# A separate, pair-contiguous DRAM tensor for the sums that wait for the gate, loaded back two units at a time

## What was changed

The part that waits for the gate is no longer kept in `out` but in a new DRAM tensor `parts` of 14 x 128 x 2048 float32 values. In it two consecutive units lie side by side in each partition's row, so that the 1 MB of a pair is one contiguous piece and a partition's row is 8 KB; in `out` a unit's row is 4 KB and the rows lie 64 KB apart. The stores and the accumulating DMAs still go unit by unit (`part_of`). The loads back take a pair at a time (`load_pair`) into four buffers of two units: both halves of `t2`, of `t8` and of `t4`, and the two neighbouring slices 1 and 2 of `logs`, for which `quad`, `third` and `line` change places in `logs`. Because `t4` is now filled as a whole, the product that was held in its first half (`first_late`) is held in the PSUM region `second`, and the small matmuls of the gate go to the region `fourth`. The final stores to `out` are as before.

```diff
--- before.py
+++ after.py
@@ -79,6 +79,9 @@
         out_unit = out.rearrange("(f c) (n r) w -> f n c (r w)", f=2, r=ROWS)
 
 
+        parts = nc.dram_tensor("parts", (LATE // 2, CH, 2 * UNIT), F32).ap()
+
+
 
         big = sb("big", [128, H * (C + 1)])
         t2 = sb("t2", [W, 2 * ROWS, CH])
@@ -91,9 +94,9 @@
         h_half = big[:, 0:H * C].rearrange("w (f r c) -> w f r c", f=2, c=CH)
         h_tile = big[:, 0:H * C].rearrange("w (f t x) -> w f t x", f=2, t=TILES)
         slot = big[:, 0:H * C].rearrange("c (u x) -> c u x", u=UNITS)
-        quad = [logs[:, k, :] for k in (0, 1)]
-        line = [logs[:, k, :] for k in (2, 3, 4)]
-        third = logs[:, 5, :]
+        quad = [logs[:, k, :] for k in (1, 0)]
+        third = logs[:, 2, :]
+        line = [logs[:, k, :] for k in (3, 4, 5)]
         simi = [logs[:, k, :] for k in (6, 7)]
         norm = [logs[:, k, :] for k in (8, 9, 10, 11)]
 
@@ -197,9 +200,15 @@
         bn_logs = sem("bn_logs")
 
 
-        back = [ring[:, ROWS * a:ROWS * (a + 1), :].rearrange("p r c -> p (r c)")
-                for ring, a in ((t2, 0), (t2, 1), (t8, 0), (t8, 1), (t4, 1))] + [third, quad[0]]
-        loaded = [sem(f"loaded{k}") for k in range(len(back))]
+
+        back_pair = [ring[:, :, :].rearrange("p r c -> p (r c)") for ring in (t2, t8, t4)
+                     ] + [logs[:, 1:3, :].rearrange("p k x -> p (k x)")]
+        PAIRS = len(back_pair)
+        loaded = [sem(f"loaded{k}") for k in range(PAIRS)]
+
+        def part_of(u):
+
+            return parts[u // 2, :, (u % 2) * UNIT:(u % 2 + 1) * UNIT]
 
         def of(u):
 
@@ -274,33 +283,32 @@
 
             for u in range(LATE):
                 sp.wait_ge(ut_ready, u + 1)
-                sp.dma_start(out_unit[u // CHUNKS, u % CHUNKS], slot[:, u, :]).then_inc(ut_stored[u % UT_RING], 16)
-
-            def load_back(u):
-
-                sp.wait_ge(p_summed[u % NORM_RING], 16 * (u // NORM_RING + 1))
-                sp.dma_start(back[u % len(back)], out_unit[u // CHUNKS, u % CHUNKS]).then_inc(loaded[u % len(back)], 16)
+                sp.dma_start(part_of(u), slot[:, u, :]).then_inc(ut_stored[u % UT_RING], 16)
+
+            def load_pair(p):
+
+                u = 2 * p
+                for v in (u, u + 1):
+                    sp.wait_ge(p_summed[v % NORM_RING], 16 * (v // NORM_RING + 1))
+                sp.dma_start(back_pair[p % PAIRS], parts[p]).then_inc(loaded[p % PAIRS], 16)
 
             sp.wait_ge(logged[0], UNITS)
             sp.wait_ge(t4_ready, 2 * BLOCKS)
-            for u in range(2):
-                load_back(u)
+            load_pair(0)
             sp.wait_ge(boxed[3], UNITS)
             sp.wait_ge(boxed[2], UNITS)
-            for u in range(2, 5):
-                load_back(u)
+            load_pair(1)
+            load_pair(2)
             for u in range(LATE):
                 sp.wait_ge(added, u + 1)
                 sp.dma_start(out_unit[u // CHUNKS, u % CHUNKS], slot[:, u, :]).then_inc(out_stored, 16)
-
-                if u == 0:
+                if u == 1:
+
                     sp.wait_ge(curve_ready, UNITS)
-                    load_back(5)
-                if u == 2:
                     sp.wait_ge(rest_summed[0], 16 * CHUNKS)
-                    load_back(6)
-                if u + len(back) < LATE:
-                    load_back(u + len(back))
+                    load_pair(PAIRS - 1)
+                if u % 2 and u // 2 + PAIRS < LATE // 2:
+                    load_pair(u // 2 + PAIRS)
             for k in range(UNITS - LATE):
                 u = LATE_ORDER[k]
                 sp.wait_ge(late_ready, k + 1)
@@ -440,7 +448,7 @@
 
                 pool.wait_ge(product_ready, y + 1)
                 pool.wait_ge(ut_stored[y % UT_RING], 16 * (y // UT_RING + 1))
-                g.dma_start(out_unit[y // CHUNKS, y % CHUNKS], norm[y % NORM_RING], accum_op=ALU.add
+                g.dma_start(part_of(y), norm[y % NORM_RING], accum_op=ALU.add
                             ).then_inc(p_summed[y % NORM_RING], 16)
 
             for i in range(UNITS):
@@ -633,11 +641,11 @@
 
             pe.wait_ge(sums_ready, 1)
             for h in range(2):
-                ins = t.matmul(second[0:HIDDEN, 0:1], w1s[:, h, :], gate[:, h:h + 1], start=(h == 0), stop=(h == 1))
+                ins = t.matmul(fourth[0:HIDDEN, 0:1], w1s[:, h, :], gate[:, h:h + 1], start=(h == 0), stop=(h == 1))
             ins.then_inc(hidden_ps, 1)
             pe.wait_ge(hidden_ready, 1)
             for h in range(2):
-                ins = t.matmul(second[:, 512 + h:513 + h], w2s[:, h * CH:(h + 1) * CH], hid[:, 2:3], start=True, stop=True)
+                ins = t.matmul(fourth[:, 512 + h:513 + h], w2s[:, h * CH:(h + 1) * CH], hid[:, 2:3], start=True, stop=True)
             ins.then_inc(gate_ps, 1)
 
         @block.scalar
@@ -1140,12 +1148,12 @@
 
             def gate_hidden():
                 dve.wait_ge(hidden_ps, 1)
-                d.tensor_scalar(hid[:, 2:3], second[0:HIDDEN, 0:1], hid[:, 1:2], 0.0, ALU.add, ALU.max
+                d.tensor_scalar(hid[:, 2:3], fourth[0:HIDDEN, 0:1], hid[:, 1:2], 0.0, ALU.add, ALU.max
                                 ).then_inc(hidden_ready, 1)
 
             def gate_argument():
                 dve.wait_ge(gate_ps, 1)
-                done(d.scalar_tensor_tensor(gate[:, 2:4], second[:, 512:514], -1.0, gate[:, 6:8], ALU.mult, ALU.add))
+                done(d.scalar_tensor_tensor(gate[:, 2:4], fourth[:, 512:514], -1.0, gate[:, 6:8], ALU.mult, ALU.add))
                 wait_own()
                 d.tensor_scalar(gate[:, 2:4], gate[:, 2:4], EXP_MAX, None, ALU.min).then_inc(gate_arg, 1)
 
@@ -1159,11 +1167,12 @@
                 dve.wait_ge(gate_ready, 1)
                 done(d.tensor_scalar(cols(ACC), cols(NE), -1.0, 1.0, ALU.mult, ALU.add))
 
-            first_late = t4[:, 0:ROWS, :].rearrange("p r c -> p (r c)")
+
+            first_late = second[:, :]
 
             def held(y, made):
 
-                dve.wait_ge(boxed[2], UNITS - 1)
+                dve.wait_ge(logged[1], UNITS)
                 dve.wait_ge(dve_done, made)
                 d.scalar_tensor_tensor(first_late, simi[y % SIMI_RING], -1.0, slot[:, y, :], ALU.add, ALU.mult
                                        ).then_inc(tail_done, 1)
@@ -1204,8 +1213,10 @@
             def add_stored(u):
 
                 dve.wait_ge(gated_by_act, u + 1)
-                dve.wait_ge(loaded[u % len(back)], 16 * (u // len(back) + 1))
-                d.tensor_tensor(slot[:, u, :], slot[:, u, :], back[u % len(back)], ALU.add).then_inc(added, 1)
+                p = u // 2
+                dve.wait_ge(loaded[p % PAIRS], 16 * (p // PAIRS + 1))
+                stored = back_pair[p % PAIRS][:, (u % 2) * UNIT:(u % 2 + 1) * UNIT]
+                d.tensor_tensor(slot[:, u, :], slot[:, u, :], stored, ALU.add).then_inc(added, 1)
 
             def later_minus_earlier(u):
 
```

## The computation

```python
x = x + (gamma0 * softmax-attention over channels (_gn(x)) + _gn(x))      # layer 0: x + _L0_conv_ref(_gn(x))
x = x + _L1_conv_ref(_gn(x), w1, b1, w2, b2, gamma, beta, moving_mean, moving_var)

def _L1_conv_ref(x, w1, b1, w2, b2, gamma, beta, moving_mean, moving_var):
    ...
    x = (x - xmin) / (xmax - xmin + EPS)
    measures = jnp.stack([_box_sum(x, k) for k in SCALES], axis=-1)      # boxes of 2, 4, 8, 16
    log_r = jnp.log(jnp.asarray(SCALES, jnp.float32))
    log_m = jnp.log(measures + EPS)
    lr_c = log_r - log_r.mean()
    alphas = jnp.einsum('bhwcs,s->bhwc', log_m, lr_c) / jnp.sum(lr_c ** 2)
    squeeze = alphas.mean(axis=(1, 2))
    excite = jax.nn.sigmoid(jax.nn.relu(squeeze @ w1 + b1) @ w2 + b2)    # the gate: needs every pixel
    ...
    alpha_norm = (alphas - moving_mean) / jnp.sqrt(moving_var + BN_EPS) * gamma + beta
    x = x * excite[:, None, None, :]
    return sim * jax.nn.sigmoid(alpha_norm) + (1.0 - sim) * x
```

## Where the time went without the edit

| | before |
|---|---|
| median of 3 runs | 762.16 us (761.16 to 805.92) |
| the profiled execution's own time | 763.41 us |
| its span, slowest core | 761.3 us (cores 753.4 to 761.3) |
| VectorE busy | 571.3 us (75%) |
| TensorE busy | 566.9 us (74%) |
| ScalarE busy | 473.4 us (62%) |
| GpSimd busy | 304.6 us (40%) |
| DMA, SyncE's queue | 78.98 MB, 31.8% of 16 engines |
| DMA, GpSimd's queue | 47.19 MB, 34.3% of 16 engines |

### One profiled run, no edit

The page is one execution under the profiler, slowest core; times in us unless marked ns, Lnnn a source line. Parts: engine busy times, 40 slices in busy tenths (PEclk is TensorE's granted clock), DMA queues, the critical chain, the costliest instruction groups (busy, mean ns, idle before and its releaser), DMA issues. The chain is left out here.

```text
span 761.3 us, 10350 instructions; the slowest of 8 cores (753.4 to 761.3 us)
## 1 busy us (share of the span) xinstructions
PE 566.9 (74%) x4027; PEld 529.8 (70%) x4027; DVE 571.3 (75%) x731; ACT 473.4 (62%) x498; POOL 304.6 (40%) x251
## 2 busy tenths in 40 slices
PE   7999999999999787787877877878878788500000
PEld 6999888888899787677777866867768788500000
DVE  0000068777777789999999999999999999999731
ACT  0000020000005899999999979999999999895900
POOL 2000001500004756767667467677676676210000
PEclk9999999999999999999999999999999999955555
DMA  7899003444400666768777676678686775999997
GB/s 204 256 271 315 7 1 111 165 139 145 160 1 29 143 135 136 172 136 171 162 142 171 139 141 151 144 152 178 136 173 139 156 142 106 221 278 324 325 330 299
DMA packets 46545, 127.63 MB, mean 168 GB/s; under 512 B 5248, under 2 KB 21664, under 8 KB 44448
## 3 DMA queue, kind: packets, MB, share of 16 engines
q0 software_dynamic: 12960, 47.19, 34.3%
q1 hardware_dynamic: 32736, 78.98, 31.8%
q10 hardware_dynamic: 800, 0.79, 0.4%
HBM read 48.31 MB, written 46.14 MB: 124 GB/s over the span
## 5 line engine op out<-in xcount | busy, mean ns | idle before, releaser
L574 PE MATMUL region<-band,t 128*128 128x128 f32 x2504 | 316.2, 283 | 82.8 <-POOL t L412 23.7
L574 PEld LDWEIGHTS region<-band,t 128*128 128x128 f32 x2504 | 299.0, 197 | 95.9 <-issue 44.1
L705 ACT ACTIVATE logs<-region 128x1024 f32<-128x1024 f32 x64 | 63.0, 1048 | 118.3 <-PE region L589 113.3
L541 PE MATMUL region<-logs 128*128 128x256 f32 x512 | 112.4, 383 | 0.0
L541 PEld LDWEIGHTS region<-logs 128*128 128x128 f32 x512 | 98.4, 192 | 13.7
L483 PE MATMUL region<-big 128*128 128x257 f32 x256 | 78.4, 388 | 3.0 <-DMA big<-in_xw 3.0
L705 ACT ACTIVATE region<-region 128x1024 f32<-128x1024 f32 x64 | 67.1, 1048 | 12.2 <-PE region L574 12.2
L424 POOL TENSOR_TENSOR logs<-logs 128x1024 f32<-128x1024 f32 x32 | 65.1, 2036 | 21.6 <-DVE logs L1238 21.5
L1116 DVE TENSOR_TENSOR logs<-logs 128x1024 f32<-128x1024 f32 x32 | 48.5, 1516 | 17.6 <-ACT logs L752 17.6
L430 POOL DMA_DIRECT2D logs<-logs x31 | 27.4, 883 | 81.7 <-ACT logs L717 81.4
L1026 DVE CUSTOM_DVE_ANT_0 big<-region,logs 128x512 f32<-128x512 f32 x61 | 42.1, 690 | 22.3 <-PE region L541 22.3
(11 more groups left out here) (195 smaller groups left out, 1077.5 us busy)
## 6 DMA issues: line engine op xcount, KB each, us to landing
logs<-logs POOLq DMA_DIRECT2D x62, 512.0 KB, 4.8
out<-big SPq DMA_DIRECT2D x60, 512.0 KB, 8.4
logs<-in_xc SPq DMA_DIRECT2D x16, 1024.0 KB, 4.8
big<-in_xw SPq DMA_DIRECT2D x14, 1024.0 KB, 14.1
out<-logs POOLq DMA_DIRECT2D x28, 512.0 KB, 8.5
t<-out SPq DMA_DIRECT2D x20, 512.0 KB, 14.8
logs<-out SPq DMA_DIRECT2D x8, 512.0 KB, 16.3
big<-in_xw SPq DMA_DIRECT2D x2, 512.0 KB, 9.0
```

The costliest lines, as they stand in the source:

```text
L541: ins = t.matmul(by_row[:, :, r, :], xt[:, n % XT_RING, at + r, jh, :], weights[:, jh, :], start=(jh == 0), stop=(jh == 1))
L574: ins = t.matmul(dst[:, j * W:(j + 1) * W], part, band[:, k, :], start=(part is parts[0]), stop=(part is parts[-1]))
L705: a.activation(dst[:, :], src[:, :], ACT.Ln, bias=EPS, scale=scale).then_inc(logged[k], 1)
```

## Forecast, written ahead of the run

DMA bandwidth was taken to bound the kernel after about 660 us. Longer rows (1 us) and one more unit requested early (1 us) gave 762.2 - 1 - 1 = 760 us, range 753 to 765.

## On the chip

Run time went up by 0.93%.

The changed kernel takes 768.81 us (median of 5 runs), the kernel before 762.16 us; the ratio is 1.0093 with a 95% interval of 1.0074 to 1.0112, about 7 us. The forecast was 760 us.

The account below looks back on a forecast made before the run.

Parts of the forecast that it names:

- It does not alter the steady stage before, whose DMA share of 0.78 is not full: Stage before the tail: the change was taken to leave it as it was, with no term in the sum.
- Longer rows would bring little: Tail: reading back in 8 KB rows gains perhaps 2% of the 14.7 MB read, 1 us of 46.
- The comparison that the forecast leaned on: Input loads in 8 KB rows, all cores loading, 318 and 300 GB/s: no better than the tail's 4 KB rows.
- One more unit in flight early: Before the first late add: six units requested instead of five, moving at most 1.6 us out of the full stretch; counted 1 us.
- the tail's two terms: Tail: 1 us gained by longer rows and 1 us by requesting six units instead of five early.
- The way to the other side: Tail: reads from the new tensor and writes to the old disturb each other, 305 instead of 320 GB/s, giving 766 us.

## Afterwards

### Why the prediction was wrong

**The main cause.** The slowdown comes from the row pitch of the new DRAM tensor, the distance from one partition's row to the next. Units are stored one by one as 128 pieces of 4 KB, and because a pair's two units lie side by side within a row, the pieces of a unit lie 8 KB apart. During the steady stage, in which the units go through the box sums and the logarithms until their slopes are reduced and the gate can be computed, a 4 KB store packet then took 296 ns on average instead of 182 ns, and a packet of the accumulating DMA to the same place 473 instead of 373 ns. The DMA share at 400 to 640 us rose from 0.73 or 0.74 to between 0.78 and 0.88 by core, VectorE waited 1.7 to 8.5 us by core, instead of at most 0.4 us, for the norm's sums, which are accumulating DMAs on the same engines and in the same queue, and the slopes were reduced 6.4 us later (665.6 instead of 659.2 us, mean of eight cores). With rows padded from 8 to 10 KB, and nothing else altered but the load, which skips the padding, the store packets took 190 ns, the slopes were reduced at 659.4 us and the ratio to the kernel before was 0.9976, against 1.0093 and 1.0098 for the change as made. That shows the pitch as the cause, with one limit: the padded rows ran on another chip than the changed kernel's second comparison, each beside the kernel before. Where the changed kernel was slow, rows of 16 KB were slow too, but no layout without loss ran on that chip, so that the effect depends on the chip as well is not excluded. The way from slow packets to a late gate is read from the traces and not shown core by core: the wait grew by 5.0 us in the mean where the delay is 6.4 us, but core 0 had stores of 345 ns and waited only 1.7 us.

**"It does not alter the steady stage before, whose DMA share of 0.78 is not full": the step that failed.** The forecast put the steady stage at 0 us of change, and it measured 6.4 us. Stores and accumulating DMAs there go to the new tensor as well; that they kept their number and size was read as keeping their cost. And a share below 1 was read as slack. It isn't where an engine waits for a transfer's landing: VectorE's wait for the norm's sums was 0.2 us before on one core and 8.2 us after, with the DMA engines still below full (0.86). The Trainium skill, "DMA: Bandwidth & Descriptors", section "Latency and other measured facts", lists HBM copies that slow down at large power-of-two row pitches and recover when a few KiB are added. That a few KiB restore the rate agrees with the 10 KB rows here (190 ns against 296). The pitches that it lists start at 512 KiB; here the slow one was 8 KB, while 64 KB was fast (186 and 191 ns).

**Longer rows would bring little: right, and even less.** The tail, the stretch behind the gate in which the sums are loaded back and the results stored, runs at almost the same rate with 8 KB loads. From 690 to 740 us an 8 KB load packet took 457 ns and a 4 KB store packet 174 ns, so that a loaded and stored pair of such pieces costs 805 ns; before, with every packet 4 KB at a mean of 200 ns, the same four pieces cost 801 ns. The expected gain of 1 us isn't seen in the rate. The comparison that the forecast leaned on was weaker than it looked: input loads at 318 and 300 GB/s were taken for loads in 8 KB rows, but in the first of the two stretches (62 to 66 us) core 4 moved 1202 packets of 1 KB and 3 of 8 KB, and in the second (66 to 70 us) 133 and 130. The next one, 70 to 74 us, had 8 KB packets alone and ran at 295 GB/s.

**One more unit in flight early, 1 us gained: not seen in the tail.** From the reduction of the slopes to the end are 98.9 us after and 98.2 us before, and 99.3 us with padded rows, where the pair loads are the same and the slow pitch is not there. So the tail's two terms, forecast at -2 us together, measured +0.7 and +1.1 us in single profiled executions, and all seven profiled executions with pair loads have 98.9 to 101.3 us there. The timed runs are kinder: without the slow pitch the change came to 0.9976 (0.9956 to 0.9997) with padded rows, which is 2 us, but to 0.9991 with 64 KB rows in a second tensor, to 0.9998 with each unit in one piece and to 1.0022 with the pairs loaded from `out`. A gain of 2 us isn't excluded, and not shown either. The forecast also said of the last adds before that each waited 2.4 to 2.7 us for its load; two between them waited 1.79 and 1.18 us. They do wait for loads, and no term was reckoned from those figures.

**The way to the other side was near in its time by luck and wrong in its reason.** A way to 766 us was named (768.81 us were measured), through reads from the new tensor and writes to the old disturbing each other in the tail. The tail ran at 323 instead of 328 GB/s (mean of eight cores), a fall of 1.4% where that way wanted 5%; the disturbance was in the stage before, between the stores and sums that go to the new tensor.

### What to carry to other kernels

A new DRAM layout has to be costed for every transfer that touches it, writes too, at the pitch that each one sees, and not only for the load that it was made for; if a half-row is written at a time, try the halves as separate contiguous pieces (4 KB rows: ratio 0.9998) or a padded row (10 KB: 0.9976). A DMA share of 0.73 in a stage wasn't room to spare here, as VectorE's wait for landings grew from 0.2 to 5.2 us in the mean when other packets became slower: look at packet times and at the waits for DMAs, also of transfers that the change leaves alone. When a change aimed at the tail moves the total, find the instruction that separates the stages and compare its start first.

### What the runs showed of the hardware

Store packets of 4 KB averaged, in the steady stage, 182 ns at a row pitch of 4 KB, 296 and 299 ns at 8 KB, 190 ns at 10 KB, 237 ns at 16 KB, and 182 to 191 ns at 64 KB. Packets of the accumulating DMA to the same place averaged 371, 473 and 483, 376, 418, and 373 to 391 ns at these pitches. I had expected no dependence at all.

The pitch does not do its harm at all times. In the first profile of the changed kernel the first three stores on cores 0 to 5, made before any accumulating DMA to the tensor, took 160 to 169 ns per packet at the same 8 KB pitch; on cores 2 to 5 the fifth store, with accumulations running, took 341 to 479 ns. But on cores 6 and 7 of the same execution the first three already took 206 to 228 ns. That the accumulating DMAs are what is needed is a guess that no run here tried.

The effect also comes and goes by neighbouring cores. When the changed kernel ran a second time, cores 6 and 7 had 179 and 186 ns while the others had 306 to 370. With 16 KB rows cores 0 and 1 had 200 and 182 ns, 4 and 5 had 181 and 192, but 2 and 3 had 355 and 226, and 6 and 7 had 307 and 244. The Trainium skill, "HBM Reference", section "Specifications (TRN2)", says that the two cores of a pair share one HBM domain and its bandwidth. The grouping by neighbours here is in keeping with that, if loosely (355 beside 226 ns); whether the two cores' transfers collide with each other, and by what rule addresses are spread, was not tried and stays open.
